# A graph network kernel: shorter even rows of rest edges, and the scan's end beside the last slots

### What does this kernel compute?

```python
def _pna_conv(x, src, dst, deg, avg_log, W_pre, b_pre, W_post, b_post, W_lin, b_lin):
    xi = x @ W_pre[:Fin]
    xj = x @ W_pre[Fin:]
    h = xi[dst] + xj[src] + b_pre
    degc = jnp.maximum(deg, 1.0)[:, None]
    mean = jax.ops.segment_sum(h, dst, N) / degc
    mean_sq = jax.ops.segment_sum(h * h, dst, N) / degc
    std = jnp.sqrt(jax.nn.relu(mean_sq - mean * mean) + EPS_VAR)
    mx = jax.ops.segment_max(h, dst, N)
    mn = jax.ops.segment_min(h, dst, N)
    ...
    agg = jnp.concatenate([mean, mx, mn, std], axis=-1)
    amp = jnp.log(degc + 1.0) / avg_log
    att = avg_log / jnp.log(degc + 1.0)
    out = jnp.concatenate([agg, agg * amp, agg * att], axis=-1)
    out = jnp.concatenate([x, out], axis=-1) @ W_post + b_post
    return out @ W_lin + b_lin
```

### What does the change do?

Rest edges are no longer kept in rows by the partition that holds the edge (up to 390 and two fixed places). Each partition's list is written to HBM, and each takes 350 edges in a row out of all lists, put together from up to three lists by three gathers. Nodes then cross partitions at other places, so the carries have masks of their own. The rows are spread over the slots below CARRY_SLOT (81, counted from 0); the carry runs in slots 81 and 82, the fix in slot 85, the gathers of ends from slot 87 on. `pre` has a form with two sets of PSUM banks; its rows go to the table before they are split; two of the five groups are split ahead of the slots and three in slots 1, 3 and 5, and the squares in slots 0, 2, 4, 6 and 7.

```diff
-REST = 392
+REST = 350
+LANE = REST + 1
+LIST = 416
+LEAST = REST // 2
...
-SCANNED = [range(s * REST // NSLOT, (s + 1) * REST // NSLOT) for s in range(NSLOT)]
+CARRY_SLOT = FRONT_SLOT[NT - 3] + 2
+SCANNED = [range(s * REST // CARRY_SLOT, (s + 1) * REST // CARRY_SLOT) if s < CARRY_SLOT else range(0)
+           for s in range(NSLOT)]
+ENDS_SLOT = max(SUM_SLOT[NT - 1], (len(GROUPS) - 1) * PAIRS + (NT * 2 * F // (3 * F)) // 2) + 1
...
+SPLIT_SLOT = {1: 2, 3: 3, 5: 4}
+SQUARE_SLOT = {0: 0, 2: 1, 4: 2, 6: 3, 7: 4}
...
 # SyncE
+            sp.wait_ge(lists_ready, 1)
+            sp.dma_start(rest_lists[0:P * LIST].rearrange("(p k) a -> p (k a)", p=P), r_bits[:, 0:LIST])\
+                .then_inc(lists_out, 16)
...
 # GpSimd: finish_scan
                 pool.wait_ge(z.fix_out, 16 * (g + 1))
+                if free is not None:
+                    pool.wait_ge(lifted, free)
                 for b in range(NT):
                     nc.gpsimd.indirect_dma_start(
                         out=EXT[:, b, :], out_offset=None, in_=table,
...
+            pool.wait_ge(lists_out, 32)
+            for i in range(3):
+                nc.gpsimd.indirect_dma_start(
+                    out=drawn[i], out_offset=None, in_=rest_lists,
+                    in_offset=bass.IndirectOffsetOnAxis(ap=laneI[:, i:i + 1], axis=0)).then_inc(lanes_in, 16)
...
 # TensorE: main_scan
-                pe.wait_ge(y_parts, l + 1)
...
-                    if b == 0 and q == 0:
-                        pe.wait_ge(parts_ready, k + 1)
+                    if b == 0:
+                        pe.wait_ge(squares_ready, NG * l + q + 1)
...
+                        if AT_FRONT[s - 1] == NT - 2:
+                            pe.wait_ge(carry_taken, l + 1)
                         turn_operands(main, l, AT_FRONT[s - 1])
...
+                    if s == CARRY_SLOT:
+                        carry_tails(l)
+                    if s == CARRY_SLOT + 1:
+                        carry_sums(l)
...
+            def dense_pre(l, d, source, gate):
+
+                def turn_group(g):
+                    pe.wait_ge(copied, ITEM_BASE[d] + g)
+                    pe.wait_ge(gate, g + 1)
+                    for t in range(GT):
+                        m = nc.tensor.transpose(pre_turn[:, t * P:(t + 1) * P],
+                                                source[:, (g * GT + t) * F:(g * GT + t + 1) * F], ident[:])
+                    m.then_inc(turned, 1)
+
+                pe.wait_ge(evac, EVAC_BASE[d])
+                if l == 1:
+                    pe.wait_ge(scales_ready, NG)
+                turn_group(0)
+                for g in range(NG):
+                    if g + 1 < NG:
+                        turn_group(g + 1)
+                    pe.wait_ge(copied, ITEM_BASE[d] + g + 1)
+                    pe.wait_ge(evac, EVAC_BASE[d] + max(g - 1, 0) * EVAC[d])
+                    for t in range(GT):
+                        m = nc.tensor.matmul(pre_out[g % 2][:, t, :], lhs[:, g % 2, t * P:(t + 1) * P],
+                                             weights[:, W_PRE[l]:W_PRE[l] + 2, :].rearrange("p a f -> p (a f)"),
+                                             start=True, stop=True)
+                    m.then_inc(product, 1)
...
                 main_scan(l)
                 pe.wait_ge(lowered, NSLOT * (l + 1))
-                carries(main, l, 2 * WIN * WINDOWS * (l + 1))
...
 # VectorE
+            def split_rows(g):
+                take_apart(tiles(Y[:], g), tiles(MEAN, g), g, 0)
+                dve.sem_inc(y_parts, 1)
...
+            def carry_over(l):
+                dve.wait_ge(main.tail_turned, l + 1)
+                for h, o0, op in ((0, ALU.add, ALU.max), (1, ALU.add, ALU.min)):
+                    link(v.tensor_tensor_scan(cin[:, h, 1:P + 1], lanem[:, h, :], carried_ps[:, h * P:(h + 1) * P],
+                                              0.0, o0, op))
+                dve.sem_inc(main.carry, 1)
+
+            def take_carry(l):
+                dve.wait_ge(main.carry_turned, l + 1)
+                v.tensor_copy(fix[:, 1, :], carried_ps[:, 2 * P:4 * P]).then_inc(carry_taken, 1)
+
+            def fix_first(l):
+                dve.wait_ge(carry_taken, l + 1)
+                dve.wait_ge(main.first_in, 16 * (l + 1))
+                for h, op in ((0, ALU.max), (1, ALU.min)):
+                    link(v.tensor_tensor(fix[:, 1, h * F:(h + 1) * F], fix[:, 0, h * F:(h + 1) * F],
+                                         fix[:, 1, h * F:(h + 1) * F], op))
+                dve.sem_inc(main.fixed, 1)
...
             # draw_rest: about 45 more small operations, and two waits
+                link(v.tensor_scalar(r_bits[:, 0:LIST], now[:, 0:LIST], 8191, None, ALU.bitwise_and))
+                dve.sem_inc(lists_ready, 1)
+
+                dve.wait_ge(lists_out, 32)
+                dve.wait_ge(lanes_in, 16 * 3)
...
             # main_scan
-                carry(main, l, EXTREME, ALU.add, ALU.max, ALU.min)
+                    if s == CARRY_SLOT + 2:
+                        take_carry(l)
+                    if s == CARRY_SLOT + 1:
+                        carry_over(l)
+                    if s == CARRY_SLOT + 4:
+                        fix_first(l)
...
-                    if s < NG:
-                        square_parts(s)
-                        if s == NG - 1:
-                            dve.sem_inc(parts_ready, 1)
+                    if s in SPLIT_SLOT:
+                        split_rows(SPLIT_SLOT[s])
+                    if s in SQUARE_SLOT:
+                        square_parts(SQUARE_SLOT[s])
+                        dve.sem_inc(squares_ready, 1)
...
             # pre
                 def split(g):
-                    v.tensor_tensor(tiles(C[:], g), acc[:, :, 0:F], over_n(V_BPRE[l], GT), ALU.add)\
-                        .then_inc(evac, 1)
-                    v.tensor_copy(tiles(Y[:], g), acc[:, :, F:2 * F]).then_inc(evac, 1)
-                    dve.wait_ge(evac, g * EVAC[d] + (EVAC_BASE[d] + EVAC[d]))
-                    dve.sem_inc(rows_ready, 1)
-                    take_apart(tiles(Y[:], g), tiles(MEAN, g), g, 0)
+                    made = pre_out[g % 2]
+                    v.tensor_copy(tiles(Y[:], g), made[:, :, F:2 * F]).then_inc(rows_ready, 1)
+                    v.tensor_tensor(tiles(C[:], g), made[:, :, 0:F], over_n(V_BPRE[l], GT), ALU.add)\
+                        .then_inc(evac, EVAC[d])
 
                 evacuate(d, split)
-                dve.sem_inc(y_parts, 1)
+                dve.wait_ge(rows_ready, NG * (l + 1))
+                open_scan(main, looped=False)
+                split_rows(0)
+                split_rows(1)
                 main_scan(l)
```

More of the change, by code:

```diff
@@ L111 @@
 AT_FRONT = {s: b for b, s in FRONT_SLOT.items()}
-SCANNED = [range(s * REST // NSLOT, (s + 1) * REST // NSLOT) for s in range(NSLOT)]
+CARRY_SLOT = FRONT_SLOT[NT - 3] + 2
+SCANNED = [range(s * REST // CARRY_SLOT, (s + 1) * REST // CARRY_SLOT) if s < CARRY_SLOT else range(0)
+           for s in range(NSLOT)]
+ENDS_SLOT = max(SUM_SLOT[NT - 1], (len(GROUPS) - 1) * PAIRS + (NT * 2 * F // (3 * F)) // 2) + 1
+assert FRONT_SLOT[NT - 2] > CARRY_SLOT and CARRY_SLOT + 4 < NSLOT and ENDS_SLOT < NSLOT
+SPLIT_SLOT = {1: 2, 3: 3, 5: 4}
+SQUARE_SLOT = {0: 0, 2: 1, 4: 2, 6: 3, 7: 4}
+for _s, _g in SPLIT_SLOT.items():
+    assert _s + 2 <= _g * GT // 2
+for _s, _g in SQUARE_SLOT.items():
+    assert (0, _g) not in [u for _t in range(_s + 1) for u in UNITS[_t]]
 SUM, EXTREME = 0, 1
@@ L207, in gnn_kernel @@
         runm = sb("runm", [P, 3, P])
+        lanem = sb("lanem", [P, 2, P])
         cin = sb("cin", [P, 2, P + 1])
@@ L248, in gnn_kernel @@
         o += P * PT // 2
+        upper = rowsf[:, o:o + P]
+        o += P
         assert o <= 2 * WIN * F
@@ L311, in gnn_kernel @@
         half_up, half_down, last_k, run_first = (tiny[:, i:i + 1] for i in (34, 35, 33, 32))
+        run_count, carried, lane_whole = (tiny[:, i:i + 1] for i in (42, 43, 44))
+        ends_up_to = lanem[:, 0, :]
+        lane_start = slices[:, 0:3]
+        laneI = slices.bitcast(I32)[:, 4:7]
         at = [cf[:, i * STEPS:(i + 1) * STEPS] for i in range(4)] + \
@@ L318, in gnn_kernel @@
         r_kI, r_int0, r_int1, r_bits, r_mask = (t.bitcast(I32) for t in at[7:12])
+        drawn = [t.bitcast(I32)[:, 0:LANE] for t in (r_load, r_open, r_head)]
         r_shift = histf[:, 0:P]
@@ L328, in gnn_kernel @@
         turn_u = ps[:, 7]
+        carried_ps = ps[:, 3]
+        pre_turn = ps[:, 0:2].rearrange("p a b -> p (a b)")
+        pre_out = [ps[:, 2 + 3 * i:5 + 3 * i].rearrange("p a (h c) -> p (a h) c", h=2)[:, 0:GT] for i in range(2)]
         consts = sem("consts")
@@ L369, in gnn_kernel @@
         parts_ready = sem("parts_ready")
+        squares_ready = sem("squares_ready")
         summed = sem("summed")
@@ L377, in gnn_kernel @@
         rest_in = sem("rest_in")
+        upper_made = sem("upper_made")
+        lists_ready = sem("lists_ready")
+        lists_out = sem("lists_out")
```

(121 more changed lines are left out.)

14 lines of the change are left out of this document (6 added, 8 removed).

### What did one profiled run look like?

One profiled execution on the slowest core, in us unless ns is written; L12 is line 12 of the kernel. 1 busy time (PEld: TensorE's weight loads), 2 busy tenths in 40 slices (PEclk: granted clock), 3 DMA queues, 4 the chain that ended last, 5 costly groups with the idle time before them and its releaser, 6 DMA issues.

```text
span 1969.9 us, 31367 instructions
## 1 busy us (share of the span) xinstructions
PE 1410.1 (72%) x11438; PEld 1050.8 (53%) x11438; DVE 1561.1 (79%) x3801; ACT 423.6 (22%) x972; POOL 919.4 (47%) x922
## 2 busy tenths in 40 slices
PE   0257777767985579898888864636898988897463
PEld 0156666667974256566566642423565666565232
DVE  7889999969027888888888864869897988896567
ACT  3356666630011001111111110200111111111001
POOL 3500000004100677677677775045767777776540
PEclk9978889898998699999999976876999999999687
DMA  5323333314522466677676642044777767665330
GB/s 123 105 84 135 142 139 140 143 67 161 181 84 70 132 213 224 220 247 235 228 238 228 217 169 91 28 156 137 232 228 229 236 223 245 222 231 201 132 109 27
DMA packets 120197, 327.57 MB, mean 166 GB/s; under 512 B 22112, under 2 KB 73648, under 8 KB 119694
## 3 DMA queue, kind: packets, MB, share of 16 engines
q1 hardware_dynamic: 66288, 157.37, 22.8%
q10 hardware_dynamic: 23470, 105.20, 15.0%
q0 software_dynamic: 30320, 63.55, 11.2%
HBM read 172.94 MB, written 153.12 MB: 166 GB/s over the span
## 4 chain that ended last, share of the span: by engine, by line
PE 38%; DVE 34%; DMA 12%; issue 6%; ACT 5%; POOL 3%; ACTq 1%; DVEq 0%; SPq 0%; POOLq 0%
PE ps L1028 19%; PE ps L1138 5%; DMA scanned<-table,rest_idx 5%; DVE scanned L1964 4%; DVE accs L1929 4%; PE ps L1121 3%; DMA counts<-A 3%; DVE scanned L1960 3%; DVE accs L1911 3%; PE ps L1150 3%; ACT A L695 3%; PE ps L1275 2%; DMA A<-counts 2%; PE ps L1235 2%; POOL scanned L973 2%
## 5 line engine op out<-in xcount | busy, mean ns | idle before, releaser
L973 POOL DMA_INDIRECT scanned<-table,rest_idx x784 | 793.1, 1012 | 507.6 <-issue 219.9
L1028 PE MATMUL ps<-big,A 125*128 125x128 bf16 (+1 forms) x7500 | 717.5, 253 | 35.4 <-ACT A L695 19.2
L1028 PEld LDWEIGHTS ps<-big,A 125*128 125x128 bf16 x7500 | 602.5, 101 | 144.6 <-ACT A L695 30.0
L1138 PE MATMUL ps<-S,big 126*128 126x500 bf16 (+1 forms) x1050 | 252.2, 380 | 118.8 <-DVE accs L1929 75.5
L1960 DVE SCALAR_TENSOR_TENSOR scanned<-scanned,rest_neg 128x128 f32<-128x128 f32 x784 | 271.1, 346 | 59.4 <-DMA scanned<-table,rest_idx 56.5
L1964 DVE SCALAR_TENSOR_TENSOR scanned<-scanned,rest_neg 128x128 f32<-128x128 f32 x784 | 270.4, 345 | 0.0
L1929 DVE TENSOR_TENSOR accs<-accs,ps 128x1000 f32<-128x1000 f32 (+1 forms) x154 | 166.6, 1081 | 86.0 <-PE ps L1150 85.2
L1138 PEld LDWEIGHTS ps<-S,big 126*128 126x128 bf16 x1050 | 98.8, 103 | 226.1 <-DVE accs L1929 98.4
L1150 PE MATMUL ps<-S,lift 128*128 128x500 bf16 (+1 forms) x350 | 99.8, 364 | 111.3 <-DVE accs L1911 74.2
L990 POOL IOTA Y<- 128x784 int32 x1 | 0.8, 786 | 365.3 <-DVEq L1767 365.3
L1911 DVE TENSOR_TENSOR accs<-accs,ps 128x1000 f32<-128x1000 f32 (+1 forms) x154 | 165.9, 1077 | 0.1
(11 more groups left out here) (327 smaller groups left out, 1421.9 us busy)
## 6 DMA issues: line engine op xcount, KB each, us to landing
rest_history<-scanned SPq DMA_DIRECT2D x112, 896.0 KB
A<-counts ACTq DMA_DIRECT2D x75, 800.0 KB
S<-picks SPq DMA_DIRECT2D x60, 640.0 KB, 6.4
picks<-S ACTq DMA_DIRECT2D x25, 800.0 KB, 3.3
counts<-A ACTq DMA_DIRECT2D x25, 800.0 KB, 3.3
scanned<-table,rest_idx POOLq DMA_INDIRECT x784
table<-Y SPq DMA_DIRECT2D x10, 320.0 KB, 2.5
S<-picks SPq DMA_DIRECT2D x10, 160.0 KB, 4.3
```

What stands on the lines that cost most here:

```text
L973: nc.gpsimd.indirect_dma_start(out=rows[:, w, s, :], out_offset=None, in_=tables[1 + l], in_offset=bass.IndirectOffsetOnAxis(ap=rest_idx[: ...
L1028: m = nc.tensor.matmul(acc[:, bank, 0:width], A[0:NB, slot, a, :], XS[0:NB, a, c, 0:width], start=a == 0 and c == 0, stop=a == NT - 1 and ...
L1138: m = nc.tensor.matmul(ps[:, bank + h, 0:len(blocks) * NB], XS[0:NB + 1, a, c, 0:F], pick[0:NB + 1, part % RING, 0:len(blocks), a % PART, ...
```

### What were the times without the change?

| | before |
|---|---|
| median of 3 runs | 1980.71 us (1974.17 to 1988.13) |
| profiled execution | 1971.69 us, span 1969.9 us |
| TensorE matmuls busy | 1410.1 us (72%) |
| VectorE busy | 1561.1 us (79%) |
| ScalarE busy | 423.6 us (22%) |
| GpSimd busy | 919.4 us (47%) |
| DMA moved | 327.57 MB, mean 166 GB/s |
| mean granted TensorE clock | 0.901 |

### What did the forecast say?

TensorE and VectorE share the limit in most slots, GpSimd's gathers bind the last group; 76 us (tails) + 8 (ahead of slots) - 2 (start) = 82 us off 1980.7, so 1899 us, range 1874 to 1926.

### Faster or slower?

Run time went down by 3.6%.

The changed kernel takes 1909.96 us (median of 10 runs, 1904.1 to 1915.35) against 1983.06 us before (10 runs, 1973.34 to 1993.02): ratio 0.9636, 95% interval 0.9611 to 0.966, 73 us less. The two profiled executions lie closer, 1911.62 against 1971.69 us, since the profiled execution of the kernel before was quicker than all ten of its timed runs.

What follows compares the result with a forecast made beforehand.

Steps and rivals of the forecast that it cites:

- the main term: Tail of each layer, from slot 78: 57 us against 95, 38 us less a layer, 76 us in all.
- three small terms: Slots ahead of the tail: nothing; splits and doubled product banks: 8 us gained in all; small operations near the start: 2 us lost.
- The tail: From slot 78: 95 us before; after, 17 for slots 78 to 80, 36 for ten rowless slots, 4 until ends land.
- No cost in the slots ahead: Most of a layer's slots: rows per slot stay the same (392 in 91, 350 in 81), so nothing expected there.
- "4 us a layer" ahead of the slots: Ahead of the slots: moved splits (16 us a layer before) mostly come back; with doubled product banks 4 us a layer, 8 in all.
- Start-up: Near the start: longer drawing of lists hides in VectorE's 63.3 us wait for the sums; small operations add 2 us.

### Why was the prediction right, and which terms failed?

The forecast was a gain of 82 us to 1899 us; measured were 1909.96 us, 73 us less. The direction, the range and the main term held; three small terms did not, and the reason why the main term could be had was priced at nothing. (Slots are the 91 steps of a PNA layer; the tail runs from slot 78 to the first merge of gathered ends.)

**Main cause, shown.** Each PNA layer needs 42 gathers fewer on GpSimd, one for each scanned row at about 1.0 us busy and 0.30 us between two, and so the rows can end ten slots early with little cost to the slots ahead. The tail fell from 89.8 to 48.6 us in layer 0 and from 91.5 to 51.8 us in layer 1. Both halves are needed. With 350 rows spread over all slots and the serial steps (carries, fix, gathers of ends) behind them the kernel took 1945.6 us; with the early end but 392 rows 1976.8 us; with neither 1984.2 us; with both 1910.0 us. Early end and serial steps beside the slots are worth 36 us with short rows and 7 us with long ones.

**The tail: the difference right, both levels too high.** The forecast put it at 95 us before and 57 us after, 38 us less a layer. It measured 89.8 and 91.5 us before, 48.6 and 51.8 us after, so 41.2 and 39.7 us less; that the two levels erred the same way brought the difference nearer than its parts. The 57 us held 17 us for slots 78 to 80, which took 13.3 and 14.9, 36 us for the ten slots left and 4 us until the first ends land, which together took 35.3 and 36.9; no end is waited for there. One reason for the quicker slots is TensorE's clock: the forecast took TensorE's times from the tail before, where the granted clock was 0.73, and in the tail after it was 0.92 and 0.89, with TensorE busy for 37.9 and 39.4 us in place of 44.8 and 44.6 us. Some 22 us of the difference come from slots 81 to 89, where VectorE no longer waits for gathers and TensorE sets the pace, and 19 us from the stretch between slot 90 and the first merge. Putting only carries, fix and gathers of ends back behind the slots cost 28 us (1937.6 us), 11 to 12 us a layer of it read in that stretch; the other 7 us a layer there came with the rows' early end, which has the store of the last rows and the gather of the first end done in time.

**No cost in the slots ahead: nearly so, with a reason that was missing.** The forecast expected nothing in slots 0 to 77, since the rows per slot stay the same. What it left out is how near the gathers are to binding there. In slots 9 to 77 a gather takes GpSimd 1.00 us and 0.30 us until the next, so 4.32 rows are 5.6 us of a slot's 6.0 us (412.6 us over 69 slots), and 4.84 rows are 6.3 us. With 392 rows ended in slot 80 these slots took 444 us a layer and VectorE waited 36 us for gathers. Leaving out 41 of those gathers and scanning all 392 rows gave 1916.9 us in place of 1976.8. So GpSimd's gathers, not VectorE's scan, are what the shorter rows relieve.

Yet at the unchanged density the stretch grew by 6.4 and 7.2 us. The trace shows the growth at single slots (43: 4.3 to 7.0 us; 53: 8.1 to 11.2 us, with one wait of 6.55 us for gathers where there had been one of 2.82 us). It goes with TensorE's clock, by these two rows of slots 9 to 77 in layer 0, before and after (columns: stretch, its length, then busy us of TensorE, its weight loads, VectorE, ScalarE, GpSimd, clock, DMA share, GB/s):

```profile
712.20:1118.50 406.30, 355.80 (x2422) 247.63 (x2420) 351.84 (x877) 53.44 (x170) 296.79 (x295) 0.99 0.69 229
718.40:1131.00 412.60, 361.08 (x2423) 249.77 (x2421) 352.63 (x878) 53.44 (x170) 297.56 (x298) 0.98 0.69 227
```

By the trace's clock records, 6.8 us of the stretch were at the lower level (1.2 GHz) in each layer before, and 19.8 and 19.5 us after; 13 us more at half speed are worth about the 6.5 us. With rows of 392 spread as before and everything else changed, layer 0 had 6.3 us at the lower level and took 406.8 us, layer 1 had 23.9 us and took 411.7 us. So it is not the new spacing alone. One fall, in slot 53, stands in both layers behind VectorE's long wait for gathers, in which TensorE stood still for 5.0 us in layer 0; whether the clock or the waits come first elsewhere stays open.

**"4 us a layer" ahead of the slots: wrong.** This was to come from splits of rows moved into early slots and from doubled product banks. Pre and what follows got 6.5 and 7.7 us shorter, and slots 0 to 8 got 7.5 and 8.7 us longer: the splits moved into slots in which VectorE was full already (9.8 us of every 10 from 650 to 680 us in the kernel before). With all splits ahead of the slots again the kernel took 1910.1 us, the same time. The work changed places and hid behind no wait, and the doubled banks brought nothing either.

**Start-up: 2 us forecast, about 5 us seen.** The drawing of the lists did stay hidden in VectorE's wait for the sums (51.1 us are left of it, 63.3 us before), as forecast, but the sums ended 5.2 us later. 2.7 us of that are there before they begin; in the second layer's sums the waits of TensorE for the count blocks are 16.5 us in place of 14.1. In the six experiments, which draw the lists in the same way, these waits were 14.8 to 17.5 us, so the 2.4 us are no more than these differ among themselves, and that the lists' traffic causes them is not shown.

**The sum.** Between the two traces it is 80.9 us less in the tails (76 forecast), 13.5 us more in slots 9 to 77 (nothing forecast), 16.2 us more in slots 0 to 8, 7.7 us less between the layers and 6.5 us less in the first pre, together 2 us more (8 us less forecast), and 5.2 us more in the start-up (2 us forecast): 60 us. The medians differ by 73 us, so the forecast of 82 us looks nearer by them than its terms are in the traces. The profiled execution of the kernel before was quicker than all its timed runs, which spread over 20 us.

### What carries over to other kernels?

Where a stream of single-row gathers runs beside other work, compare rows per slot times the gather's pace with the slot's length before spreading it: here, under the slot (3.85 against 4.31 rows of 1.3 us in slots of 6 us) 32 more rows cost 7 to 8 us a layer, about 0.2 us each, and over it (4.84 rows) 35 more cost 31 us, 0.9 us each. A tail with serial transfers is emptied by ending its feeder early, but only if the feeder was shortened enough that the earlier slots do not take it at their expense. Work that is moved into slots where its engine is over 90% busy has only changed places.

### What did the runs show of the hardware?

An indirect gather of 128 rows of 512 B holds GpSimd for 0.94 us at the least and 1.0 us in the mean, with 0.30 us until the next even when nothing is waited for; the closest pace seen is 1.25 us a gather, and 41 gathers fewer in each of two layers took 60 us off a kernel (1976.8 to 1916.9 us). The Trainium skill ("DMA: Bandwidth & Descriptors", section "Anatomy of one DMA — SWDGE (gpsimd) path") lists the generation of descriptors as "small, variable" and has the fixed cost, about 2 us, dominated by completion latency. For transfers that wait for each other the size is near: in the chain of the kernel before, the write of the fixed ends took 2.47 us and the gather of the first ends 2.87 us; how much of it is completion latency no run here shows. For gathers in a row that cost does not set the pace: their transfers overlap, and the time on GpSimd, which is not small, is what adds up.

Lifting the limit of the gathers moved TensorE's granted clock too: 0.95 over slots 9 to 77 with 392 gathers a layer, 0.98 with 351, at the same VectorE work; TensorE was busy for 83% of the first stretch and 87% of the second. In the tail of layer 0 the clock went from 0.73 to 0.92 with the change, where TensorE's busy share rose from 50% to 78%:

```profile
1118.50:1208.20 89.70, 44.77 (x304) 33.70 (x305) 47.02 (x166) 7.50 (x24) 56.57 (x58) 0.73 0.46 156
```
```profile
1131.00:1179.60 48.60, 37.87 (x305) 29.76 (x305) 24.50 (x82) 7.50 (x24) 14.02 (x15) 0.92 0.35 117
```
